# All slot lists read by one indirect DMA, turned by TensorE and kept in SBUF, with gathers four tiles ahead

**Profile.** The page is one execution under the profiler, slowest core; times in us unless marked ns, Lnnn a source line. Parts: engine busy times, 40 slices in busy tenths (PEclk is TensorE's granted clock), DMA queues, the critical chain, the costliest instruction groups (busy, mean ns, idle before and its releaser), DMA issues.

```text
span 909.0 us, 16747 instructions
## 1 busy us (share of the span) xinstructions
PE 768.3 (85%) x3566; PEld 622.4 (68%) x3567; DVE 595.4 (65%) x1068; ACT 403.4 (44%) x663; POOL 311.6 (34%) x352
## 2 busy tenths in 40 slices
PE   5354825256699999999999999999999999999993
PEld 2123524245588888878888887887788878888882
DVE  3678948397484855875757667577757565766542
ACT  2999758622142523353333524435533253442221
POOL 1331736475323322232323333332323222332221
PEclk9765655556799999999999999999999999999998
DMA  8501102115564552655736465586557445632332
GB/s 279 196 1 47 47 12 82 48 48 159 151 162 122 140 136 55 179 165 141 210 64 191 111 187 133 136 217 185 144 163 187 95 101 164 177 94 47 57 58 42
DMA packets 70706, 112.06 MB, mean 123 GB/s; under 512 B 29894, under 2 KB 32198, under 8 KB 70598
## 3 DMA queue, kind: packets, MB, share of 16 engines
q1 hardware_dynamic: 32454, 74.22, 23.5%
q0 software_dynamic: 18416, 36.53, 20.3%
q10 hardware_dynamic: 19728, 0.15, 1.2%
HBM read 84.05 MB, written 28.90 MB: 124 GB/s over the span
## 4 chain that ended last, share of the span: by engine, by line
PE 72%; ACT 11%; DVE 5%; another core or an unknown queue 4%; issue 4%; POOL 2%; ACTq 1%; DMA 1%; DVEq 0%; SPq 0%; POOLq 0%
PE gate_up_ps L852 40%; PE bank L852 22%; PE bank L842 3%; PE bank L834 3%; ACT marks L518 3%; ACT bgu L518 3%; PE bank L736 1%; ACT x_sb L531 1%; POOL step_u L412 1%; ACT w L655 1%; ACT A L528 1%; ACT xn L549 1%; DMA gam<-n_L_xattn_gamma_raw_dram 1%; PE gate_up_ps L741 0%
## 5 line engine op out<-in xcount | busy, mean ns | idle before, releaser
L852 PE MATMUL gate_up_ps<-w,xh 128*128 (+1 forms) x1152 | 364.5, 398 | 1.5 <-DVE xl L1032 1.5
L852 PEld LDWEIGHTS gate_up_ps<-w,xh 128*128 128x128 f32 x1152 | 212.6, 190 | 42.8 <-issue 1.9
L437 POOL DMA_INDIRECT out_dram<-yb,aslot x72 | 131.9, 1832 | 286.8 <-ACT yb L636 254.0
L852 PE MATMUL gate_up_ps<-w,xl 128*128 (+1 forms) x576 | 226.2, 393 | 0.0
L852 PE MATMUL bank<-w,hh 128*128 (+1 forms) x576 | 179.5, 393 | 7.3 <-DVE hl L1037 6.2
L629 ACT ACTIVATE sg<-gc 128x512 f32<-128x512 f32 x72 | 45.6, 634 | 228.5 <-DVE gc L1047 211.7
L1043 DVE TENSOR_TENSOR gu<-gate_up_ps,bgu 128x1024 f32<-128x1024 f32 x72 | 88.1, 1224 | 76.5 <-PE gate_up_ps L852 47.4
L428 POOL DMA_INDIRECT xg<-xn_rows,gslot x75 | 76.1, 1015 | 179.1 <-DMA gslot<-slot_rows 149.3
L852 PEld LDWEIGHTS bank<-w,hh 128*128 128x128 f32 x576 | 107.1, 188 | 35.8 <-issue 14.1
L1037 DVE TENSOR_TENSOR hl<-bank,hh 128x512 fp32r<-128x512 f32 x72 | 49.5, 688 | 117.3 <-ACT hh L623 105.6
L852 PEld LDWEIGHTS gate_up_ps<-w,xl 128*128 128x128 f32 x576 | 108.9, 189 | 23.6
(11 more groups left out here) (209 smaller groups left out, 796.0 us busy)
## 6 DMA issues: line engine op xcount, KB each, us to landing
raw_w<-_L_ffn_gate_up_proj_dram SPq DMA_DIRECT2D x64, 512.0 KB
raw_w<-in_L_ffn_down_proj_dram SPq DMA_DIRECT2D x64, 256.0 KB
bgu<-n_gate_up_proj_bias_dram SPq DMA_DIRECT2D x16, 512.0 KB
x_sb<-in_x_dram SPq DMA_DIRECT2D x4, 1024.0 KB, 11.5
xn_rows<-xn SPq DMA_DIRECT2D x4, 1024.0 KB
out_dram<-x_sb SPq DMA_DIRECT2D x4, 1024.0 KB
xg<-xn_rows,gslot POOLq DMA_INDIRECT x75
out_dram<-yb,aslot POOLq DMA_INDIRECT x72
```

What stands on the lines that cost most here:

```text
L437: pool.indirect_dma_start(out_v, bass.IndirectOffsetOnAxis(aslot[:, k, 0:1], 0), yb[:, k % 2, :], None, bounds_check=TOKENS - 1, oob_is_er ...
L852: last = nc.tensor.matmul(out_ps, lhs[:, rows], w[:, bass.ds(buf, 1), part, c, cols].rearrange("p a d -> p (a d)"), start=(m == 0), stop=( ...
```

**Timings so far.**

| what | before |
|---|---|
| time, median of 3 | 915.58 us |
| profiled execution: its own time / its span | 910.78 / 909.0 us |
| PE busy | 768.3 us (85%) |
| DVE / ACT / POOL busy | 595.4 / 403.4 / 311.6 us |
| tiles computed (`gu<-gate_up_ps` x72) | 72 |
| `xg` gather instruction on POOL, x75 | 1015 ns mean |
| first gather of a tile begins / its first transpose on PE begins | 209.4 / 213.7 us |
| queue q10 (ScalarE's and other small transfers) | 19728 packets, 0.15 MB, 1.2% of 16 engines' span |
| granted TensorE clock over the span | 0.899 |

**Computes.**

```python
x = x + xattn(ctx_512, layernorm(x), Wq, Wk, gamma_raw)
# mixture of experts on xn = layernorm(x):
logits = xn @ router_weight.T + router_bias            # 16 experts
top_val, top_idx = jax.lax.top_k(logits, 4)
scores = softmax(top_val)                              # 4 per token
gate_up = einsum('th,ehd->etd', xn, gate_up_proj) + gate_up_proj_bias
gate, up = min(gate_up[..., ::2], 7), clip(gate_up[..., 1::2], -7, 7)
glu = gate * sigmoid(1.702 * gate)
out = einsum('etd,edh->eth', (up + 1) * glu, down_proj) + down_proj_bias
x = x + sum over experts of (out * score of that expert)
```

**Patch.** The second row of the table (where each tile's pairs lie) and all per-tile DMAs of pairs are dropped. Instead one indirect DMA reads, for up to 76 tiles, one row of 128 pairs each into the partitions of an SBUF buffer; VectorE separates tokens and scores, TensorE turns both, and VectorE writes them to `lists`, where column T holds the pairs of tile T. This sits in step 3, the last of the four fixed tiles: between the second gate_up half of tile 3 and the down product of tile 2. The gathers of tiles 4 to 7 come after it, and the turn and the split of tile 4's rows move from before the second gate_up half of tile 3 to the end of step 3 on all three engines. Gathers then stand four tiles ahead, not three. In the rolled loop GpSimd copies the pairs of a tile from `lists` twice, for the gather and for the add. The core of the diff:

```diff
-        tile_tab = sb("tile_tab", [1, 2, TABLE], i32)
+        tile_tab = sb("tile_tab", [1, TABLE], i32)
+        lists = sb("lists", [P, TABLE, 2], u32)
+        list_i = sb("list_i", [P, 1], u32)
...
             sp.wait_ge(S["words_done"], 1)
-            for row in range(2):
-                sp.dma_start(tile_tab[0:1, row, :], words[0:TABLE, row:row + 1]).then_inc(S["table_in"], 16)
-            sp.wait_ge(S["table_in"], 32)
-            sp.wait_ge(S["scat"], 16 * RT * TOP_K * NB)
-            for T in range(1, UNROLL):
-                k = (T + 3) % UNROLL
-                sp.wait_ge(gathered[k], 16)
-                tile = field(sp, word(sp, 1, T), "slots_3")
-                sp.dma_start(gslot[:, k, :], slot_d[bass.ds(tile * P, P), :]).then_inc(gslot_in[k], 16)
+            sp.dma_start(tile_tab[0:1, :], words[0:TABLE, :]).then_inc(S["table_in"], 16)
 
             for e in range(2, min(4, E)):
...
@@ -421,40 +420,66 @@
 
             def gather(T, k):
 
-                pool.wait_ge(gslot_in[k], slot_count(T, k))
+                if known(T, FROZEN):
+                    pool.wait_ge(gslot_in[k], 16)
+                elif known(T, FROZEN + 1):
+                    pool.wait_ge(S["lists_done"], 2)
                 if not known(T, UNROLL):
                     pool.wait_ge(S["xT_ps"], T - UNROLL + 1)
                 pool.sem_inc(S["turn"], 1)
+                if not isinstance(T, int):
+                    pool.tensor_copy(gslot[:, k, :], lists[:, bass.ds(T, 1), :].rearrange("p a t -> p (a t)")).then_inc(S["listed"], 1)
+                    pool.wait_ge(S["listed"], 2 * T)
+                    pool.sem_inc(S["turn"], 1)
+                own = gslot[:, k, 0:1] if known(T, FROZEN) or not isinstance(T, int) else lists[:, T, 0:1]
                 pool.indirect_dma_start(xg[:, k, :], None, xn_d,
-                                        bass.IndirectOffsetOnAxis(gslot[:, k, 0:1], 0)).then_inc(gathered[k], 16)
+                                        bass.IndirectOffsetOnAxis(own, 0)).then_inc(gathered[k], 16)
+
+            def own_list(T, k):
+
+                pool.sem_inc(S["turn"], 1)
+                row = lists[:, T, :] if isinstance(T, int) else lists[:, bass.ds(T, 1), :].rearrange("p a t -> p (a t)")
+                pool.tensor_copy(aslot[:, k, :], row).then_inc(S["listed"], 1)
 
             def add(T, k):
 
                 pool.wait_ge(S["y_done"], T + 1)
                 if not known(T):
                     pool.wait_ge(S["added"], 16 * T)
+                if not isinstance(T, int):
+                    pool.wait_ge(S["listed"], 2 * T + 2 * AHEAD + 1)
                 pool.sem_inc(S["turn"], 1)
-                pool.indirect_dma_start(out_v, bass.IndirectOffsetOnAxis(aslot[:, k, 0:1], 0),
+                own = aslot[:, k, 0:1] if known(T, FROZEN) or not isinstance(T, int) else lists[:, T, 0:1]
+                pool.indirect_dma_start(out_v, bass.IndirectOffsetOnAxis(own, 0),
                                         yb[:, k % 2, :], None, bounds_check=TOKENS - 1, oob_is_err=False,
                                         compute_op=ALU.add).then_inc(S["added"], 16)
 
             def step(T, k):
-                gather(T + 3, (k + 3) % UNROLL)
-                if not known(T):
-                    add(T - 1, (k - 1) % UNROLL)
+                gather(T + AHEAD, k)
+                add(T - 1, (k - 1) % UNROLL)
+                if not known(T, UNROLL * SURE - 1):
+                    own_list(T, k)
 
             for T in range(FROZEN):
                 gather(T, T)
             scatter(NB, NT * TOP_K)
+            pool.wait_ge(S["acc_out"], 16 * NB)
+            add(0, 0)
+            pool.wait_ge(S["list_at"], 1)
+            pool.wait_ge(S["scat"], 16 * RT * TOP_K * NB)
+            pool.indirect_dma_start(list_rows, None, list_d,
+                                    bass.IndirectOffsetOnAxis(list_i[:], 0)).then_inc(S["lists_in"], 16)
             pool.wait_ge(S["xn2_out"], 16 * NB)
-            pool.wait_ge(S["acc_out"], 16 * NB)
-            for T in range(1, FROZEN):
-                gather(T + 3, (T + 3) % UNROLL)
-                add(T - 1, T - 1)
+            add(1, 1)
+            for T in range(FROZEN, 2 * FROZEN - 1):
+                gather(T, T % UNROLL)
+            add(2, 2)
+            gather(2 * FROZEN - 1, FROZEN - 1)
             pool.wait_ge(S["table_done"], 1)
             final = final_lap(pool)
...
-            def load_slots(tile, k, buf, done):
-                act.dma_start(buf[:, k, :], slot_d[bass.ds(tile * P, P), :]).then_inc(done[k], 16)
-
             def high_x(T, k):
...
             def scale_y(T, k):
-                act.wait_ge(aslot_in[k], slot_count(T, k))
+                if known(T, FROZEN):
+                    act.wait_ge(aslot_in[k], 16)
+                elif isinstance(T, int):
+                    act.wait_ge(S["lists_done"], 2)
+                else:
+                    act.wait_ge(S["listed"], 2 * T + 2 * AHEAD + 1)
+                own = lists[:, T, :] if isinstance(T, int) and not known(T, FROZEN) else aslot[:, k, :]
                 act.wait_ge(S["y_ps"], T + 2)
                 if not known(T, 2):
                     act.wait_ge(S["added"], 16 * (T - 1))
                 nc.scalar.mul(yb[:, k % 2, :], ps_y[k % 2][:],
-                              aslot[:, k, 1:2].bitcast(fp32)).then_inc(S["y_done"], 1)
+                              own[:, 1:2].bitcast(fp32)).then_inc(S["y_done"], 1)
...
             def step(T, k):
 
-                offs = 0
                 if not known(T, FROZEN):
-                    own, offs = word(act, 0, T), word(act, 1, T)
-                    load_slots(field(act, offs, "slots_3"), (k + 3) % UNROLL, gslot, gslot_in)
+                    own = word(act, T)
                 if not known(T):
                     high_h(T - 1, (k - 1) % UNROLL)
-                high_x(T + 1, (k + 1) % UNROLL)
+                if not known(T, FROZEN) or T < FROZEN - 1:
+                    high_x(T + 1, (k + 1) % UNROLL)
                 if not known(T, FROZEN):
                     split_high(own, "early")
...
-                if not known(T, 3):
-                    act.wait_ge(S["added"], 16 * (T - 2))
                 if known(T, FROZEN) and T == FROZEN - 1:
-                    act.wait_ge(S["table_in"], 32)
-                    offs = word(act, 1, T)
-                if not known(T, FROZEN - 1):
-                    load_slots(field(act, offs, "slots_1"), (k + 1) % UNROLL, aslot, aslot_in)
-
+                    high_x(T + 1, (k + 1) % UNROLL)
 
             exponentials(EARLY)
...
 
+            def lists_across():
+                pe.wait_ge(S["list_split"], 2)
+                pe.wait_ge(S["xl_done"], FROZEN)
+                for t in range(2):
+                    last = T_(ps_list[:, t, :], list_f[:, t, :], ident[:])
+                last.then_inc(S["list_ps"], 1)
+
...
-                tr_x(T + 1, (k + 1) % UNROLL)
+                if not isinstance(T, int) or T != FROZEN - 1:
+                    tr_x(T + 1, (k + 1) % UNROLL)
                 if known(T):
                     bias_rows(EARLY)
                 if known(T, 2) and T == 1:
                     pe.wait_ge(S["bo_done"], NT)
                 gate_up(T, k, 1, buf)
+                if known(T, FROZEN) and T == FROZEN - 1:
+                    lists_across()
                 if not known(T):
                     down(T - 1, (k - 1) % UNROLL, field(pe, own, "buffer_before"))
+                if known(T, FROZEN) and T == FROZEN - 1:
+                    pe.wait_ge(S["lists_done"], 2)
+                    tr_x(T + 1, (k + 1) % UNROLL)
...
             def step(T, k):
-                own = word(dve, 0, T)
+                own = word(dve, T)
                 if not known(T):
                     low_h(T - 1, (k - 1) % UNROLL)
-                low_x(T + 1, (k + 1) % UNROLL)
+                if not known(T, FROZEN) or T < FROZEN - 1:
+                    low_x(T + 1, (k + 1) % UNROLL)
+                else:
+                    slot_lists()
                 gate(T, k, field(dve, own, "bias"))
                 if not known(T, FROZEN):
                     split_low(own)
                 elif T >= FROZEN - 2:
                     split_first(T - (FROZEN - 2))
+                if known(T, FROZEN) and T == FROZEN - 1:
+                    low_x(T + 1, (k + 1) % UNROLL)
+
+            def slot_lists():
+
+                dve.wait_ge(S["lists_in"], 16)
+                rows = list_rows.rearrange("p (s t) -> p t s", t=2)
+                V.tensor_copy(list_f[:, 0, :], rows[:, 0, :]).then_inc(S["list_split"], 1)
+                V.tensor_copy(list_f[:, 1, :], rows[:, 1, :].bitcast(fp32)).then_inc(S["list_split"], 1)
+                dve.wait_ge(S["list_ps"], 1)
+                V.tensor_copy(lists[:, :, 0], ps_list[:, 0, 0:TABLE]).then_inc(S["lists_done"], 1)
+                V.tensor_copy(lists[:, :, 1].bitcast(fp32), ps_list[:, 1, 0:TABLE]).then_inc(S["lists_done"], 1)
...
```

(49 more changed lines are left out.)

**Estimate beforehand.** The prediction took TensorE to set the time of the tile loop, with the cost at the fourth tile's hand-over. Its terms, +7.2 + 0.7 - 0.7, gave about +7 us, so 922.5 us, range 915 to 929 us.

**Effect.** Slower: a run takes 1.0% more time than it did.

The changed kernel takes 925.63 us (median of 4 runs, 923.62 to 926.97), the kernel before 915.62 us (median of 4). The ratio is 1.0102, 95% interval 1.0053 to 1.015: slower by about 10 us. The profiled execution of the changed kernel took 923.62 us, its span is 921.8 us.

What follows compares the result with a forecast made beforehand.

Steps and rivals of the forecast that it cites:

- likeliest case: Whole kernel: a time within 1% of the kernel before, chance 0.62, against 0.33 for slower and 0.05 for faster.
- The loop gains 0 to 1 us, since its small DMAs are off the path: Tile loop: removing the small DMAs of pairs returns a few tenths, put at 0 to 1 us.
- TensorE starts tile 4 about 7.2 us later: Hand-over at the fourth tile: VectorE makes low x last, ending near 271.5 us, so TensorE starts about 7.2 us later.
- The gather should land before that, and ScalarE's cast hides: Hand-over: tile 4's gather, issued near 263 us, lands before low x ends; the 0.59 us cast hides behind the second split.
- the chain that the sum priced: VectorE before tile 4: list copies, gate of tile 3, two weight splits, then low x, ending near 271.5 us.
- VectorE's order alone: Hand-over: low x last in VectorE's step delays TensorE's start of tile 4 by about 7.2 us.
- The clock term: After TensorE's pause of 6 us before tile 4: up to 1.5 us more through the clock, 0.7 in the sum.
- The way to a faster time: Tile loop: the 6.2 us of low-h waits come from ScalarE's DMA work; without them and with a shorter hand-over, about 913 us.

**Why the prediction was right, and which steps were off.**

The main cause of the outcome is one hand-over. The list work put tile 4's rows (TensorE's transposes, then high x on ScalarE and low x on VectorE) at the end of the fourth tile's step, and TensorE, which in the loop has almost no idle time, started tile 4 22.74 us after the transposes of tile 1's h (the mark, from here on) instead of 15.64: 7.10 us. After the pause the first half of tile 4 ran mostly at the lower clock, 4.68 us instead of 2.73, at a granted clock of 0.58: another 1.95 us. Together they are 9.05 of the 10 us that the medians differ by (925.63 against 915.62 us). With only this order put into the kernel before, without any lists, tile 4 started 22.28 us after the mark and the kernel took 925.33 us. With the list work kept, but tile 4's gather made early and its high and low parts put ahead of the weight splits, it took 918.84 us, and its ratio to before had an interval of 0.9987 to 1.0046.

The forecast was 922.5 us with a range of 915 to 929 us. Its likeliest case was a time within 1% of the kernel before (chance 0.62); the ratio of 1.0102 lies just beyond it.

- **"The loop gains 0 to 1 us, since its small DMAs are off the path": right at the low end.** From tile 3's transposes of h to the last ones the trace shows 625.14 us against 625.36 and 625.58 in two traces of before. Over all traces the kernels with DMAs of pairs took 624.84 to 625.58 us here and those with lists 625.14 to 626.00, so no gain is shown, where the forecast's sum counted 0.7 us. GpSimd's gathers lost their 131.4 us of waiting for pairs and the two copies per tile in the rolled loop cost it 0.8 us each; neither reached TensorE, whose waits on the low part of h were 6.2 us before and 7.1 after.
- **"TensorE starts tile 4 about 7.2 us later": right in size,** 7.10 us measured. The terms were: gate of tile 3 later by the list copies, two splits of 3.43 us together, low x of 0.68 us. In the trace gate began at 264.59, 13.82 us after the mark, where before it was 13.25: later by 0.57 us, not 1. Measured from the mark, the splits ended 0.42 us later than before where the sum took 0.7, and TensorE began 0.31 us after low x had ended (273.20 us), which it did not count. The two misses cancel, so the last tenths are luck.
- **"The gather should land before that, and ScalarE's cast hides": true by 0.76 us only, and incomplete as a cause.** The transposes of tile 4's rows began only at 270.35 us, 4.83 us after the start of GpSimd's gather instruction and 3.34 us after TensorE had gone idle. High x then ended at 271.84 us, 0.76 us before the splits. So the chain that the sum priced did end last, but a second one of nearly equal length stood beside it, and each hid the other. Putting tile 4's high x and low x ahead of the splits alone brought the start of tile 4 forward by 0.5 us (the kernel took 922.85 us in one series and 924.12 in another); the early gather alone by 0.03 us (927.07 us, not separable from the changed kernel); both together by 4.21 us, and the clock stayed up. The forecast blamed VectorE's order alone. That gives the right size for the change, and the wrong answer to what undoing this order returns.
- **The clock term was mis-sized.** It was put at 0 to 1.5 us, 0.7 in the sum, for a pause of about 6 us. It measured 1.95 us in the changed kernel, 2.07 with the order alone in the kernel before (a pause of 6.06 us) and 2.55 with the early gather (6.06 us too). That is 1.25 of the 3.1 us between 922.5 us and the result; the loop's gain that did not show is 0.5, and 1.2 us are not explained (below). With the pause cut to 1.84 us by both edits it was 0.14 us, at a granted clock of 1.00. While the granted clock was 0.58, one group of three matmuls (a pair and its low part) followed another every 1.28 us, later at 1.00 every 0.68: about the ratio of the two levels, 1.2 and 2.4 GHz. The Trainium skill, "TensorE: Matmul & The Clock Gate", section "Part 1: The HAM clock gate", names these two as the clock's idle and busy states and says that the number of matmuls at the lower one varies from run to run of one kernel. The runs agree: equal pauses of 6.06 us cost 2.07 and 2.55 us, and of two traces of the unchanged kernel, one ran the last down product with a first pair of 0.73 us and the other with 1.22 us, after the same waits of 1.13 and 1.77 us.
- **The way to a faster time, that TensorE's waits on the low part of h came from ScalarE's DMAs of pairs, did not happen:** with those DMAs gone they went from 6 to 8 in number and from 6.2 to 7.1 us.

The sum of what the trace shows, 7.10 + 1.95 - 0.22 = 8.8 us, lies inside the interval of the medians' difference (4.9 to 13.7 us, from the ratio's); the other 1.2 us are not explained. With both edits 2.89 us of late start, and 3.1 us in the medians, are left. There, tile 4's transposes still stand behind the down product of tile 2: they begin 16.09 us after the mark, where before tile 4 itself began at 15.64. They take 0.60 us, and TensorE then idles 1.84 us for low x, 2.89 us in all. In the kernel with the order alone these transposes began 15.62 us after the mark, so the list work in front of them held TensorE 0.47 us.

The gather's 4.83 us passed with the core's DMA engines at a share of 0.87 and 253 GB/s from 262 to 274 us, while the next expert's weights came in. The first gather of the kernel can be set beside it, as in five of these traces TensorE waited for that one too. In the second trace of the kernel before:

```profile
209.71 0.99 POOL L428 DMA_INDIRECT xg<-xn_rows,gslot  x1 [4.05 <-DMA gslot<-slot_rows]
213.54 1.12 PE L834 MATMUL bank<-ident,xg 128*128 128x128 f32 x4 [0.27 <-DMA xg<-xn_rows,gslot]
```

There and in the four others 3.75 to 3.95 us passed, at a DMA share of 0.54 to 0.58 and 140 to 151 GB/s. So most of the 4.83 us is what such a gather takes at the lower load as well, and about 1 us is left for the load. The Trainium skill, "DMA: Bandwidth & Descriptors", section "Latency and other measured facts", says that access to HBM takes longer under high load. The two figures are in line with that, but no run here tried tile 4's gather without the weights, so the cause of this 1 us is open.

**What to carry to other kernels.**

When one engine is full, ask of a change not what it saves per round but where it bends the order once: a single prologue step cost 9 us here, and 68 tiles without DMAs of pairs gave back nothing that shows. Follow every chain into the late instruction, the gather's as well as the in-order engine's. Here two tied, so undoing either alone returned at most 0.5 us of the start, and only both brought back 4.2 us of it and 1.8 of the clock. Price a pause of a busy TensorE twice, for its length and for the stretch at the lower clock behind it.

**What the runs showed that was not expected.**

Code that the change doesn't touch differs by more than many effects under study. VectorE waited 7.4 us before the gate of tile 0 in one trace of the kernel before and 10.5 us in the other, with no semaphore of this kernel that the profile names as the releaser:

```profile
DVE gu L1043 <- remote: 7.4, 1, 7.4
```

In the other traces it was 6.5 to 11.3 us. TensorE's transposes of tile 0's h stand behind this gate: they waited 8.61 us in the first trace of the kernel before and 12.51 us in the second. What VectorE waits for there was not tried.
